# Output projection moved behind the full-array products of a turn, and VectorE's steps reordered, in a linear-attention stage on 8 cores

## The chip, the cores and the metric

One Trainium2 chip, eight cores, all running the same program. Time is device microseconds (us) of the slowest core. TensorE (PE), VectorE (DVE), ScalarE (ACT), GpSimd (POOL) and SyncE (SP) each work through their own list of instructions in order and wait for each other through semaphores.

## What is computed

Four layers on x of shape (1, 4096, 256), each `x = x + f(layernorm(x))` or close to it: a linear attention with a second-order Taylor feature map, a feed-forward layer with FP4 rounding, a state-space layer, and softmax attention with eight experts. The change touches only the first. Cut to what matters:

```python
q, k, v = x @ Wq.T, x @ Wk.T, x @ Wv.T            # 16 heads, q and k of 16, v of 64 columns
qf, kf = taylor_exp(q), taylor_exp(k)             # [1, x, x*x], 273 features
for each chunk of 128 rows:
    attn = (qi @ ki.T) * mask
    num = attn @ vi + qi @ S
    den = attn.sum(-1) + qi @ z
    yi = num / (den + EPS)
    S, z = S + ki.T @ vi, z + ki.sum()
return y @ Wo.T
```

## The kernel before

`taylor_attention` (L204) is the first stage. Every core runs all of it: 4096 rows in `NT` = 32 tiles of 128. Only later stages split work over cores, so this stage is the same on each core.

The stage is software-pipelined. A **turn** i works on tile i, and on tiles before and behind it by fixed lags. `TURN` (L292) is the order of a turn as PE and ACT follow it; each entry is a kind, a lag and a part. `ORDER` spells it out for all turns. The kinds, with the lines of their matmuls:

- `sc` scores of tile i+1, in two halves (L748, half the rows of the array, "64*128" in the profile);
- `out` outputs of tile i, in two halves: 16 products with the masked weights `pk`, 16 with the state `S` (L113, half the columns, "128*64"), 8 with the state `SB` (L780, quarters, "64*64");
- `p` the output projection of tile i-1: 24 full-array products, three for each of 8 pieces, because each operand is split in a high and a rest part (L104 to L106, 256 columns);
- `jn` the new state of tile i, in three parts (L113, and L800 with "128*32");
- `a` differences of queries (L731, "64*128"), `bk`/`bq` transposes of keys and queries (L717), `qk` and `v` projections of tile i+3 (L104 to L106, 512 columns, full array), `yT` transposes of the output (L810), `xT` transposes of the input of tile i+4 (L691).

Kinds in `READ` write to `ring`, three PSUM banks handed round in that same order; each waits until the item three places earlier (`BEFORE`) has been read. `out` writes `ob` and `jn` writes `jn`, one buffer each: the next `out` waits until VectorE has made `y` of the one before (`y_done`), the next `jn` until VectorE has added the last one to the state (`s_done`).

VectorE has its own hand-written order, `STEPS` (L519), entries of step, lag and part. The steps that matter: `sum_keys` (L446), `products` (L453), `sum_products` (L459), `take_opposite` (L466), which make the key features of tile i+1; `scale` (L479, L482, L486), the quotient `y`; `add_state` (L505); `keep_causal` (L472), which masks `pk`; `rest_of_x` (L407), `rest_of_keys` (L422), `rest_of_queries` (L414), `rest_of_y` (L428), the rest parts that full-precision products need; `add` (L512, L514), which adds the projection to x and takes statistics of the sum; `norm` (L435). In turns 4 to 21, one of 18 pieces of the next layer's weights is rounded as well: `scale_piece` (L870 to L878) behind `take_opposite`, then a product on POOL (L882), then `round_piece` (L886 to L897) behind `norm`, then POOL again (L901, L907). In turns 0 to 2 statistics of later tiles stand in their place, with `other_variances` at the end of turn 2. In the last turn, 31, `sum_variances` follows `add` of tile 30, ACT takes the root (L183) ahead of its part of `yT` of tile 31, and `sum_inverses` follows.

Of the kernel before, what the change touches and what calls it, by code (L numbers as in the profile page):

```python
# [18 lines left out]
NT = T // P  # L19
# [178 lines left out]
def negative_shift(dve, g, t0, t1):  # L198

    dve.scalar_tensor_tensor(g.shift[:, t0:t1], g.mean[:, t0:t1], -1.0, g.rstd[:, t0:t1], ALU.mult, ALU.mult  # L200
                             ).then_inc(g.shifted, 1)


def taylor_attention(nc, g, a, quantized):  # L204
# [37 lines left out]
    with Scope(nc, "tay") as st:  # L242
# [22 lines left out]
        yT = Halves(st, "yT", [P, KY, P])  # L265
        raw_o = st.sb("raw_o", [P, KY, D])
        ring = st.ps("ring", [P, 3, BLK])
        sc = st.ps("sc", [P, 2, BLK])
        ob = st.ps("ob", [P, 2, BLK])
        jn = st.ps("jn", [P, BLK])  # L270
# [18 lines left out]

        READ = {"xT": (x_rest, 1), "qk": (qk_moved, 1), "v": (v_moved, NV), "bq": (q_copied, 1), "bk": (k_rest, 1),  # L290
                "a": (a_moved, NG), "yT": (y_rest, NY), "p": (x_done, 1)}
        TURN = [("sc", 1, 0), ("out", 0, 0), ("p", -1, 0), ("jn", 0, 0), ("a", 1, 0), ("a", 1, 1),  # L292
                ("sc", 1, 1), ("out", 0, 1), ("a", 1, 2), ("a", 1, 3), ("jn", 0, 1), ("bk", 2, 0), ("bq", 2, 0),
                ("qk", 3, 0), ("v", 3, 0), ("v", 3, 1), ("jn", 0, 2), ("yT", 0, 0), ("yT", 0, 1), ("xT", 4, 0)]
        ORDER = [(kind, i + lag, part) for i in range(-4, NT + 1) for kind, lag, part in TURN
                 if 0 <= i + lag < NT and not (kind == "jn" and i + lag == NT - 1)]
        RING = [item for item in ORDER if item[0] in READ]
# [46 lines left out]
        def rest_of_weight(eng, n, done):  # L344
            w, raw, some = weights[n][0:3]
            eng.wait_ge(w_high, n + 1)
            eng.tensor_tensor(w.rest[some], raw[some], w.high[some].bitcast(F32), ALU.subtract
                              ).then_inc(done, 1)
# [23 lines left out]
        with nc.Block() as block:  # L372

            @block.sync
            def _(sp):
                load(sp, 0, FIRST)
                load_weights(sp)
                load_output_weight(sp)
                load(sp, FIRST, NT)
                transfers(sp)  # L380
                sp.wait_ge(jn_ready, NJ * (NT - 1))
                for i, sem in enumerate(g.quant_loaded):
                    some = slice(i * PER_LOAD, (i + 1) * PER_LOAD)
                    sp.dma_start(g.quant[:, some, :], quantized[some, :, :].rearrange("n p c -> p n c")
                                 ).then_inc(sem, 16)
                for n, (_, _, _, _, cols) in enumerate(weight_pieces()):
                    if cols % P:

                        sp.wait_ge(g.quant_loaded[n // PER_LOAD], 16)
                        sp.dma_start(g.quant[:, n, cols:D], quantized[n, :, cols - FR:cols]  # L390
                                     ).then_inc(g.quant_loaded[n // PER_LOAD], 16)
# [7 lines left out]
            def _(dve):  # L399
# [109 lines left out]
                def add(n):  # L509
# [5 lines left out]
                    if n == NT - 2:  # L515
                        statistics_of_sum.then_inc(last_but_one, 1)

                OF_KEYS = (sum_keys, products, sum_products, take_opposite)
                STEPS = [(sum_keys, 1, ()), (products, 1, ()), (sum_products, 1, ()), (rest_of_x, 3, ()),  # L519
                         (take_opposite, 1, ()), (scale, 0, (0,)), (add, -1, ()),  # L520
                         (keep_causal, 1, (0,)), (add_state, 0, (0,)), (norm, 4, ()), (scale, 0, (1,)),
                         (add_state, 0, (1,)), (rest_of_keys, 2, ()), (keep_causal, 1, (1,)), (rest_of_queries, 2, ()),
                         (last_products, 3, ()), (add_state, 0, (2,)), (rest_of_y, 0, (0,)),
                         (rest_of_y, 0, (1,))]

                norm(0)
                rest_of_weight(dve, 0, w_rest)
# [6 lines left out]
                for i in range(-3, NT + 1):  # L534
                    for step, lag, part in STEPS:
                        if (step, i + lag) in ((norm, 1), (rest_of_x, 0)):
                            continue
                        if 0 <= i + lag < NT and not (step in (add_state, *OF_KEYS) and i + lag == NT - 1):
                            step(i + lag, *part)
                        if i == NT - 1 and step is add:  # L540

                            dve.wait_ge(last_but_one, 1)
                            sum_variances(dve)
                        if i == NT - 1 and step is norm:
                            sum_inverses(dve)
                            negative_shift(dve, g, 0, NT - 1)
                        if i == -3 and step is last_products:
                            rest_of_weight(dve, 3, o_rest)
                            rest_of_weight(dve, 4, o_rest)
                        if i == -2 and step is norm:  # L550
                            statistics(dve, FIRST, SECOND)
                        if i == -1 and step is norm:
                            dve.wait_ge(six_done, SECOND)
                            second_variances(dve)
                        if i == 0 and step is sum_products:
                            second_inverses(dve)
                        if i >= 0 and step is norm:

                            if i < TURNS:
                                t0 = SECOND + i * PER_TURN  # L560
                                statistics(dve, t0, t0 + PER_GAP)
                            if i == TURNS:
                                other_inverses(dve)
                            round_piece(dve, i - TURNS - 1)
                        if 0 <= i < TURNS and step is last_products:
                            t0 = SECOND + i * PER_TURN
                            statistics(dve, t0 + PER_GAP, t0 + PER_TURN)
                            if i == TURNS - 1:
                                dve.wait_ge(six_done, NT)
                                other_variances(dve)  # L570
                        if step is take_opposite:
                            scale_piece(dve, i - TURNS - 1)
# [1674 lines left out]
def softmax_attention(nc, g, k_parts, q_parts):  # L2247
# [6 lines left out]
    SLOTS = 4  # L2254
    STEPS = NT // TPB
    LOADS = 2 * ROW_TILES * len(QSLOT)
# [8 lines left out]

    maxima = [[] for _ in range(H * STEPS)]
    small = [[] for _ in range(H * STEPS)]
    first = []
    for h in range(H):
        for u in range(MAXIMA):  # L2270
            s = h * STEPS - LEAD + u * STEPS // MAXIMA
            (first if s < 0 else maxima[s]).append(("max", h, u // PAIRS, u % PAIRS))
        s = (h + 1) * STEPS - LEAD
        (first if s < 0 else small[s]).append(("turn", h))
# [621 lines left out]
def build(nc, a, out):  # L2896
# [5 lines left out]
    with Scope(nc, "all") as st:  # L2902
# [8 lines left out]
        with Scope(nc, "x") as xs:  # L2911
# [3 lines left out]
            zs = xs.enter_context(Scope(nc, "z"))  # L2915
            g.quant = zs.enter_context(nc.sbuf_tensor("z_quant", [P, len(weight_pieces()), D], F32, side="right"))
            taylor_attention(nc, g, a, quantized)
            load_projections(nc, g, a, xs)
            ws = xs.enter_context(Scope(nc, "w"))
# [75 lines left out]
```

## Time and profile before

| | us |
|---|---|
| runs | 1656.91, 1663.00, 1701.74 (median 1663.0) |
| the profiled execution, its own time | 1660.11 |
| its span, slowest core (core 7) | 1658.4 |
| spans of the other cores | 1650.2 to 1655.9 |
| granted TensorE clock of the cores | 0.971 to 0.977 |

Over the whole span PE is busy 1566.6 us (94%), DVE 1329.5 us (80%), ACT 969.5 us (58%), POOL 394.8 us (24%). In the profile, PEld is the weight load that overlaps PE. A merged row of a timeline gives the start of a run of like instructions and the time to the end of the last; ends of matmuls are modelled, so starts are what to compare. Busy time of a pipelined engine includes overlap: what a step costs is best read from its start to the next start.

### The profile page before, as it was taken

To read this page: it belongs to the slowest core of one execution; us is meant where nothing else is said; L and a number is where in the kernel's file an instruction comes from. 1 tells how busy PE (TensorE), PEld (TensorE's weight loads), DVE (VectorE), ACT (ScalarE), POOL (GpSimd) and SP (SyncE) were. 2 spreads that over 40 slices of the span, in tenths; PEclk is the share of its full clock that TensorE was granted. 3 is DMA by queue.
4 is the path that set the end of the run, shared out by engine and by line. 5 is a ranking of instruction groups with operands and counts; after the bars stand their busy time and mean duration, and the time that the engine had idled before them with its cause. 6 is when DMAs were issued, how large, how long until landed. Compare 5 with 4: busy or idle time off the path is not lost. (4 is left out here: it accounts for less than half of the span.)

```text
span 1658.4 us, 42293 instructions; the slowest of 8 cores (1650.2 to 1658.4 us)
## 1 busy us (share of the span) xinstructions
PE 1566.6 (94%) x17798; PEld 1176.2 (71%) x17798; DVE 1329.5 (80%) x2209; ACT 969.5 (58%) x1391; POOL 394.8 (24%) x338
## 2 busy tenths in 40 slices
PE   6999999999999999799999799997978999999987
PEld 4888888888888888689999667775853444444443
DVE  6988888888887777678887567778777999999927
ACT  5444444444444444488776556654733787777871
POOL 1000000000000000299997466545000000000001
PEclk9999999999999999999999999998986999999999
DMA  5000000000000000400000000000353333344000
GB/s 170 2 3 15 15 14 15 15 14 15 15 11 2 2 2 3 110 1 1 1 1 1 23 1 1 1 1 1 126 152 51 56 62 62 62 62 66 2 2 13
DMA packets 34284, 48.58 MB, mean 29 GB/s; under 512 B 7288, under 2 KB 25472, under 8 KB 32640
## 3 DMA queue, kind: packets, MB, share of 16 engines
q1 hardware_dynamic: 34096, 45.86, 12.3%
q8 instruction: 143, 2.34, 0.6%
q14 instruction: 45, 0.37, 0.1%
HBM read 32.28 MB, written 12.32 MB: 27 GB/s over the span
## 5 line engine op out<-in xcount | busy, mean ns | idle before, releaser
L2411 DVE TENSOR_REDUCE soft_pm<-soft_ring 128x1 f32<-128x1024 f32 x256 | 310.5, 1223 | 28.0 <-PE soft_ring L2475 19.8
L2397 ACT ACTIVATE x_X<-soft_ring 128x1024 f32<-128x1024 f32 x256 | 262.1, 1025 | 100.9 <-PE soft_ring L2485 98.1
L632 ACT ACTIVATE tay_qaT<-tay_ring 128x512 f32<-128x512 f32 x128 | 69.5, 595 | 187.3 <-PE tay_ring L731 187.3
L2512 PE MATMUL soft_acc<-x_X,x_V 128*32 128x256 f32 x2048 | 164.7, 394 | 1.7 <-ACT x_X L2397 0.8
L642 ACT ACTIVATE tay_pk<-tay_sc 128x1024 f32<-128x1024 f32 x64 | 65.6, 1025 | 67.5 <-PE tay_ob L113 67.2
L882 POOL TENSOR_TENSOR tay_piece<-tay_piece,tay_inv 128x256 f32<-128x256 f32 (+1 forms) x18 | 11.0, 609 | 358.8 <-DVE tay_inv L878 358.8
L2485 PE MATMUL soft_ring<-soft_q,soft_k 50*128 50x512 f32 x384 | 96.1, 497 | 0.0
L2475 PE MATMUL soft_ring<-soft_k,soft_q 48*128 48x512 f32 x384 | 89.0, 462 | 1.9 <-DVE soft_pm L2411 1.9
L505 DVE SCALAR_TENSOR_TENSOR tay_S<-tay_jn,tay_count,tay_S 128x455 f32<-128x455 f32 (+1 forms) x90 | 51.9, 576 | 48.5 <-PE tay_jn L800 34.2
L2512 PEld LDWEIGHTS soft_acc<-x_X,x_V 128*32 128x32 f32 x2048 | 40.5, 108 | 67.7 <-issue 60.7
L113 PEld LDWEIGHTS tay_jn<-tay_vt,z_quant 128*64 128x64 f32 x1984 | 65.5, 137 | 27.0 <-issue 23.0
L2485 PEld LDWEIGHTS soft_ring<-soft_q,soft_k 50*128 50x128 f32 x384 | 35.7, 183 | 61.3 <-issue 38.7
L113 PE MATMUL tay_jn<-tay_vt,z_quant 128*64 128x65 f32 x1984 | 78.2, 226 | 0.9 <-DVE tay_S L505 0.9
L472 DVE SCALAR_TENSOR_TENSOR tay_pk<-tay_pk,tay_mask 128x1024 f32<-128x1024 f32 x64 | 77.6, 1212 | 0.5 <-ACT tay_pk L642 0.5
L104 PE MATMUL tay_ring<-tay_wo_high,tay_yT_high 128*128 128x256 f32 x256 | 75.8, 296 | 0.1
L1158 POOL TENSOR_TENSOR ffn_v<-ffn_v,ffn_e 128x960 f32<-128x960 f32 (+2 forms) x37 | 73.4, 1985 | 6.7 <-DVE ffn_v L1153 6.7
L113 PE MATMUL tay_ob<-tay_vt,tay_pk 128*64 128x65 f32 x2048 | 73.8, 224 | 0.7 <-issue 0.7
L2374 POOL TENSOR_TENSOR x_U<-x_U,x_be 128x1024 f32<-128x1024 f32 x1 | 2.4, 2382 | 300.0 <-DMA x_g<-in_g 300.0
L105 PE MATMUL tay_ring<-tay_wo_rest,tay_yT_high 128*128 128x256 f32 x256 | 72.4, 283 | 0.0
L106 PE MATMUL tay_ring<-tay_wo_high,tay_yT_rest 128*128 128x256 f32 x256 | 71.9, 281 | 0.0
L113 PEld LDWEIGHTS tay_ob<-tay_vt,tay_pk 128*64 128x64 f32 x2048 | 65.0, 137 | 9.4 <-issue 1.0
L113 PE MATMUL tay_ob<-tay_S,tay_qaT 128*64 128x65 f32 x1984 | 68.6, 221 | 1.0 <-DVE tay_SB L505 0.9
(423 smaller groups left out, 4665.8 us busy)
## 6 DMA issues: line engine op xcount, KB each, us to landing
soft_k<-k SPq DMA_DIRECT2D x72, 128.0 KB, 4.1
k<-x_parts SPq DMA_DIRECT2D x16, 512.0 KB, 3.9
x_X<-in_x SPq DMA_DIRECT2D x3, 1024.0 KB, 14.6
quantized<-tay_piece SPq DMA_DIRECT2D x18, 128.0 KB, 1.7
z_quant<-quantized SPq DMA_DIRECT2D x6, 384.0 KB, 8.7
soft_q<-q SPq DMA_DIRECT2D x72, 32.0 KB, 3.8
x_k<-k SPq DMA_DIRECT2D x18, 128.0 KB, 4.0
x_we<-in_We SPq DMA_DIRECT2D x8, 256.0 KB
```

Of the source, the lines that this page charges most:

```text
L104: pe.matmul(out, a_high, b_high, start=start, stop=False)
L105: pe.matmul(out, a_high, b_rest, start=False, stop=False)
L106: return pe.matmul(out, a_rest, b_high, start=False, stop=stop)
L113: last = pe.matmul(out[c:c + COLUMN_TILE], lhsT[:, c:c + COLUMN_TILE], rhs, start=start, stop=stop, skip_group_check=True)
L472: dve.scalar_tensor_tensor(p, p, 1.0, mask[:, :].unsqueeze(1).to_broadcast([P, HALF, P]), ALU.add, ALU.mult).then_inc(masked, 1)
L632: act.activation(own[:, :, r * PAIR:r * PAIR + PAIR, :], ring[:, BANK["a", n, part], :].rearrange("p (j c t) -> p j c t", j=2, t=P), ACT.S ...
L1158: self.done(pool.tensor_tensor(self.flat(self.w.v), self.flat(self.w.v), self.flat(self.w.e2), ALU.subtract))
L2397: act.activation(pk[:, t % 2, 2 * half:2 * half + 2, :], ring[:, SLOT["sc", t, half], :, :], ACT.Exp).then_inc(exp_done, 1)
L2411: dve.tensor_reduce(pm[h % 2][:, qt, kb:kb + 1], ring[:, SLOT["max", h, qt, kb], :, :], axis=AX.XY, op=ALU.max).then_inc(max_done, 1)
L2475: last = pe.matmul(to[:, r, :], qst[i][rows, qt * P:qt * P + P], kst[i][rows, kb * BLK:kb * BLK + BLK], start=True, stop=True)
L2485: last = pe.matmul(to[:, r, :], kst[h % SLOTS][rows, key:key + P], qst[h % SLOTS][rows, :], start=True, stop=True)
L2512: last = pe.matmul(acc[h % 2][CG * j:CG * j + CG, QUERIES[part]], g.V[:, tile, h, :], pk[:, t % 2, j, QUERIES[part]], start=s == 0 and par ...
```

## The change

In `TURN`, `("p", -1, 0)` moves from behind the first `out` to behind the two `v`, ahead of the third `jn`. The order of the ring's banks follows. In `STEPS`, `products`, the first `scale` and the first `add_state` go to the front, `sum_keys` behind them; `add` goes from behind the first `scale` to behind `last_products`; the second `scale` goes behind `rest_of_keys`; `rest_of_queries` goes ahead of the second `keep_causal`. `sum_inverses` of the last turn goes from behind `norm` to behind the last `rest_of_y`. No instruction is added, removed or resized.

```diff
-        TURN = [("sc", 1, 0), ("out", 0, 0), ("p", -1, 0), ("jn", 0, 0), ("a", 1, 0), ("a", 1, 1),
+        TURN = [("sc", 1, 0), ("out", 0, 0), ("jn", 0, 0), ("a", 1, 0), ("a", 1, 1),
                 ("sc", 1, 1), ("out", 0, 1), ("a", 1, 2), ("a", 1, 3), ("jn", 0, 1), ("bk", 2, 0), ("bq", 2, 0),
-                ("qk", 3, 0), ("v", 3, 0), ("v", 3, 1), ("jn", 0, 2), ("yT", 0, 0), ("yT", 0, 1), ("xT", 4, 0)]
+                ("qk", 3, 0), ("v", 3, 0), ("v", 3, 1), ("p", -1, 0), ("jn", 0, 2), ("yT", 0, 0), ("yT", 0, 1),
+                ("xT", 4, 0)]
...
-                STEPS = [(sum_keys, 1, ()), (products, 1, ()), (sum_products, 1, ()), (rest_of_x, 3, ()),
-                         (take_opposite, 1, ()), (scale, 0, (0,)), (add, -1, ()),
-                         (keep_causal, 1, (0,)), (add_state, 0, (0,)), (norm, 4, ()), (scale, 0, (1,)),
-                         (add_state, 0, (1,)), (rest_of_keys, 2, ()), (keep_causal, 1, (1,)), (rest_of_queries, 2, ()),
-                         (last_products, 3, ()), (add_state, 0, (2,)), (rest_of_y, 0, (0,)),
-                         (rest_of_y, 0, (1,))]
+                STEPS = [(products, 1, ()), (scale, 0, (0,)), (add_state, 0, (0,)), (sum_keys, 1, ()),
+                         (sum_products, 1, ()), (rest_of_x, 3, ()), (take_opposite, 1, ()), (keep_causal, 1, (0,)),
+                         (norm, 4, ()), (add_state, 0, (1,)), (rest_of_keys, 2, ()), (scale, 0, (1,)),
+                         (rest_of_queries, 2, ()), (keep_causal, 1, (1,)), (last_products, 3, ()), (add, -1, ()),
+                         (add_state, 0, (2,)), (rest_of_y, 0, (0,)), (rest_of_y, 0, (1,))]
...
-                        if i == NT - 1 and step is norm:
+                        if i == NT - 1 and step is rest_of_y and part == (1,):
                             sum_inverses(dve)
```

## Rows read from the trace of the kernel before

**Rows 1.** Busy time by stretch: us; then per engine busy (xinstructions), granted clock, DMA

```profile
24.00:620.00 596.00, 593.12 (x9867) 505.74 (x9867) 502.20 (x996) 292.81 (x502) 34.83 (x54) 1.00 0.04 12
```

**Rows 2.** Waits, 60 to 650 us: who waited for whom, total us, times, longest

```profile
PE tay_sc L748 <- DVE tay_qbT_own_rest L414: 1.6, 1, 1.6
...
PEld tay_ring L104 <- DVE tay_kbT_rest L422: 4.7, 28, 0.2
...
DVE tay_S L505 <- PE tay_jn L800: 34.2, 26, 1.3
```

**Rows 3.** Timeline of PE in turn 13: start us, length us, operation [idle before]

```profile
305.29 0.68 PE L780 MATMUL tay_ob<-tay_SB,tay_qbT 64*64 64x130 f32 x16
...
305.89 0.39 PE L104 MATMUL tay_ring<-tay_wo_high,tay_yT_high 128*128 128x256 f32 x1
...
306.12 0.28 PE L105 MATMUL tay_ring<-tay_wo_rest,tay_yT_high 128*128 128x256 f32 x1
...
308.89 1.04 PE L113 MATMUL tay_jn<-tay_vt,z_quant 128*64 128x65 f32 x28
...
311.23 1.15 PE L113 MATMUL tay_ob<-tay_vt,tay_pk 128*64 128x65 f32 x32
...
317.81 0.39 PE L104 MATMUL tay_ring<-tay_wv_high,tay_xnT_high 128*128 128x512 f32 x1
...
320.38 0.40 PE L106 MATMUL tay_ring<-tay_wv_high,tay_xnT_rest 128*128 128x512 f32 x1
320.70 0.46 PE L113 MATMUL tay_jn<-tay_vt,z_quant 128*64 128x65 f32 x8
```

**Rows 4.** Timeline of VectorE in the same turn, and the next turn's first row

```profile
304.74 0.41 DVE L446 TENSOR_REDUCE tay_ksum<-tay_lin 128x16 f32<-128x256 f32 x1
305.06 2.02 DVE L453 TENSOR_TENSOR z_quant<-tay_lin 128x1792 f32<-128x1792 f32 x1
...
308.82 0.10 DVE L479 TENSOR_SCALAR tay_den<-tay_ob 128x8 f32<-128x8 f32 x1
...
309.20 0.69 DVE L486 TENSOR_TENSOR tay_y<-tay_ob,tay_rec 128x512 f32<-128x512 f32 x1
309.81 0.41 DVE L512 TENSOR_TENSOR x_X<-x_X,tay_ring 128x256 f32<-128x256 f32 x1
...
310.60 1.21 DVE L472 SCALAR_TENSOR_TENSOR tay_pk<-tay_pk,tay_mask 128x1024 f32<-128x1024 f32 x1
311.72 0.68 DVE L505 SCALAR_TENSOR_TENSOR tay_S<-tay_jn,tay_count,tay_S 128x455 f32<-128x455 f32 x1
...
313.29 0.43 DVE L897 SCALAR_TENSOR_TENSOR tay_piece<-tay_piece,tay_unit 128x256 f32<-128x256 f32 x1
...
316.89 0.75 DVE L422 SCALAR_TENSOR_TENSOR tay_kbT_rest<-tay_ring,tay_count,tay_kbT_high 128x512 fp32r<-128x512 f32 x1 [0.61 <-ACT tay_kbT_high L623]
...
325.30 0.41 DVE L446 TENSOR_REDUCE tay_ksum<-tay_lin 128x16 f32<-128x256 f32 x1
```

**Rows 5.** Timelines of POOL and VectorE: a weight piece's product; a later overlap

```profile
308.98 0.62 POOL L882 TENSOR_TENSOR tay_piece<-tay_piece,tay_inv 128x256 f32<-128x256 f32 x1 [14.34 <-DVE tay_inv L878]
...
692.84 0.73 POOL L1158 TENSOR_TENSOR ffn_v<-ffn_v,ffn_e 128x256 f32<-128x256 f32 x1 [1.71 <-DVE ffn_v L1153]
...
692.99 0.60 DVE L174 TENSOR_TENSOR ffn_ln_a<-all_six 128x1 f32<-128x1 f32 x1
693.62 0.16 DVE L175 TENSOR_TENSOR ffn_ln_a<-ffn_ln_a 128x1 f32<-128x1 f32 x1
```

**Rows 6.** The stage's end: waits of PE, 645 to 684 us, then two timeline rows

```profile
PE tay_ob L780 <- issue: 2.2, 1, 2.2
...
PE tay_jn L113 <- DVE tay_S L505: 0.9, 1, 0.9
...
671.78 0.42 DVE L512 TENSOR_TENSOR x_X<-x_X,tay_ring 128x256 f32<-128x256 f32 x1 [1.84 <-PE tay_ring L106]
...
674.34 0.23 ACT L183 ACTIVATE tay_ln_a<-tay_ln_v 128x31 f32<-128x31 f32 x1 [8.02 <-DVE tay_ln_v L179]
```

## The prediction, made before the changed kernel was run

> **What bounds the kernel now.** I read the share of each engine by stretch first. In the steady part of the stage TensorE is busy 593.1 of 596.0 us at the full granted clock (2.4 GHz), VectorE 502.2, ScalarE 292.8 [rows 1]. The reader should see that nothing but TensorE's own list can set the time there, so I looked next at who makes it wait. In 590 us, one row has it waiting for VectorE, 1.6 us and once; its weight loads wait 28 times, 0.17 us each, for `rest_of_keys` [rows 2]. That last row matters: it is the one place where TensorE arrives at a semaphore just as it is set. Last I read one turn instruction by instruction, TensorE's [rows 3] and VectorE's [rows 4]. From `sum_keys` of one turn to that of the next is 325.30 - 304.74 = 20.56 us, and VectorE idles in it before `rest_of_keys` (0.61) and before the third state part (34.2 us over 26 turns, 1.3 each) [rows 2, 4].
>
> So the change can give time only by shortening TensorE's list, and can cost time only by letting VectorE arrive later than TensorE.
>
> **TensorE's part.** No matmul is removed. What differs is how often the shape of the array changes between neighbours. Before, from the start of the L780 run to the projection is 305.89 - 305.29 = 0.60 us, from there to `jn` 308.89 - 305.89 = 3.00, and from the last product of `v` to `jn` 320.70 - 320.38 = 0.32: 3.92 in all [rows 3]. Inside the projection the first step takes 0.23, the other 23 (3.00 - 0.23) / 23 = 0.12 each; the products of `v` follow each other by (320.38 - 317.81) / 11 = 0.23 [rows 3]. After the change: L780 to `jn`, 0.60 as its exit to `p` takes; last product of `v` to the projection, 0.23, as they are both full-array; the projection to `jn` without its dear first step, 3.00 - 0.11 = 2.89. Sum 3.72. One change of shape fewer, 0.20 us per turn. The exit from L780 into `jn` does not occur in the trace: at the low end it takes all of the 0.20 and the gain is 0; at the high end it costs nothing beyond L780's own length, which may add another 0.1. I take 0.20, since the exit depends in [rows 3] on what is left more than on what is entered. It counts in the 29 turns 1 to 29, which have full-array work before the third `jn`: 29 x 0.20 = 5.8 us (bounds 0 and 8.7).
>
> The Trainium skill says it in one rule (TensorEngine Tiling (Array Packing), Key Properties): changing the tiling mode, not just the tile, drains the engine. The trace agrees as to direction, with 0.32 where 0.23 would do; the size above is the rows' alone.
>
> **VectorE's part: is it in time?** Everything on TensorE between the first `out` and `v` now comes 0.60 + 3.00 - 0.60 = 3.00 us earlier against the start of a turn. So each of VectorE's answers in that stretch is due 3.00 us earlier, and the work ahead of it had to be rearranged. I go through the dues.
>
> - The quotient: the second `out` starts at 311.23, and needs the first `y`. Before, `y` ended at 309.20 + 0.69 = 309.89. Now it is due at 308.23. VectorE starts its list where `sum_keys` stood, 304.74; `products` takes 2.02, `scale` 309.89 - 308.82 = 1.07: ready at 307.83, with 0.40 to spare [rows 3, 4]. Left behind `sum_keys`, features and piece as before, it would be 1.7 late: that is why it must go in front.
> - The keys: `rest_of_keys` started at 316.89 at the moment ScalarE had its half, and TensorE took it at once (317.64 to 317.81) [rows 2 to 4]. There was no slack in TensorE; now it is due to start at 313.89. VectorE's unbroken run before it was 304.74 to 313.29 + 0.43 = 313.72, or 8.98. From it goes `add`, 310.60 - 309.81 = 0.79, and the second `add_state` joins, 0.69; the second `scale` has been put behind. 8.98 - 0.79 + 0.69 = 8.88, so it is ready at 313.62: 0.27 to spare [rows 4]. This holds for the 18 turns with a weight piece; others carry less there.
> - `add` with its statistics, 0.79, goes where VectorE idled 1.3 ahead of the third state part [rows 2]. It waits for the projection, which now ends just before that `jn`. By the time `jn` takes, 0.32 + about 1 us, it is done, and the ring bank it releases is wanted by `xT` only behind `yT`. Cost nothing; if that cover were gone, the third state part would be late by up to 0.79, and the first `out` of the next turn stands behind it.
> - The ring: three places ahead of `p` now stands `qk`, read by ScalarE under `v`; `xT` waits for `add` as above; `a`, `bk`, `bq` move with TensorE and keep their distances. Nothing there. No DMA is issued by a moved step; SP's next piece starts when POOL ends, earlier than before.
>
> **POOL against the mask product.** Behind L878 stood `scale`, which reads PSUM, and POOL's product L882 ran beside it at 308.98 in 0.62 us. Now `keep_causal`, 1.21 us [rows 4], stands there, and both of its operands lie in SBUF, as do those of L882. The trace shows what such a pair can do, the other way round: L174, a VectorE product of one column with both operands in SBUF, took 0.60 us while POOL's L1158 ran, where its like L175 right behind took 0.16; it ended 0.02 us after L1158 [rows 5]. If POOL's product must wait for `keep_causal` to end, it is done 1.21 + 0.62 = 1.83 us after it began; `round_piece` without a wait would come 1.21 + 0.40 (`norm`, as long as `add`'s 0.41) less overlaps, some 1.45 after. So `round_piece` and `rest_of_keys` come 0.4 later, where 0.27 are to spare: 0.13 us of stall in each of 18 turns, 2.3 us. At the other bound POOL is not held, 0. I take 1.0, in between, as the rows show only the mirror case.
>
> The Trainium skill (SBUF — State Buffer, "SBUF: two separate sides") has it as an exclusive lock: whichever of the two starts first holds the pair for its whole instruction. By that rule the sum takes the 2.3 and not the 1.0. The 0.60 of L174 agrees; for a POOL product behind VectorE no row above speaks.
>
> **The ends of the stage.** In turn 29 there is no `qk` and `v`, and TensorE waits 1.6 for the queries [rows 2]; in turn 30, 0.9 between the second and third `jn` for the state [rows 6]. The projection now stands in both gaps: up to 2.5 gained. But VectorE then meets `add`, masks and queries in another order and gives some back; I take 1.5 (0 to 2.5). In turn 31 `add` of tile 30 comes after both `out`, and ScalarE's root waits for it ahead of `yT`: from `add` to the end of the root is 674.34 + 0.23 - 671.78 = 2.8 us [rows 6], which lay beside the second `out` and now lies on the path, partly beside the transposes. I take a loss of 1.5 (0 to 2.8). TensorE's 2.2 us stop without a cause there [rows 6] I leave as it is. Turns 0 to 3, where statistics fill VectorE, I leave at 0.
>
> **Sum.** -5.8 + 1.0 - 1.5 + 1.5 = -4.8 us. The profiled execution took 1660.1 us, of which 1658.4 is its span; so 1655.3, which I call 1655. The runs' median is 1663.0, with 1656.9 the lowest, so the own time stands in their middle and a repeat may fall 3 us to either side.
>
> **The rivals.**
> 1. *Forecast*, one drain per turn is saved, VectorE in time or nearly: gains of 3 to 9 us, 1651 to 1657. Chance 0.60.
> 2. *The keys are late.* The wait that takes the place of the drain: POOL held by the mask product, or another 0.4 us that VectorE's list turns out longer, since waits on its own semaphores no longer have other work between (`sum_products` now directly follows `sum_keys`). 0.27 is little for it; against it, the forecast already exposes the longest path. At 0.2 us of stall per piece turn, 18 x 0.2 = 3.6 comes back in place of the 1.0, 1658; at 0.35 it is 6.3 and 1661. I give it 1657 to 1661. Chance 0.22.
> 3. *Slower: the quotient is late.* One place: the second `out` behind `y`, 0.40 to spare. It decides from 0.6 us later than I sum, because then the stall equals the 0.20 saved, in all turns. At 1.0 us later it is 0.6 of stall less 0.2, times 31 = 12 us, 1672. For it: `products` is the longest single step of VectorE and stands in front; against it: 304.74 + 2.02 + 1.07 are plain rows of what runs back to back. Chance 0.10.
> 4. *It does not do what it says*: the drain is a price of leaving a quarter-array run for anything else, `jn` pays it with what `p` saved, and only the ends move: 1660. Chance 0.08.
>
> **How the numbers follow.** The range takes in the forecast, rivals 2 and 4, and 3 us of spread of repeats beyond them: 1651 - 4 = 1647 to 1661 + 3 = 1664; rival 3 is left out. About 2% (33 us) is what a measurement of this kernel can tell from no change. Slower by that needs over a microsecond of stall in every turn, beyond rival 3: 0.04. Faster by that has no source in TensorE's list, with 0.30 per turn as its bound: 0.03. Within 2%: 0.93.
>
> **What would show each step.** The turn, `sum_keys` or `products` to the next, goes from 20.56 to 20.36 in turns 22 to 28, and to between 20.36 and 20.49 in 4 to 21; if 20.36 in both, POOL is not held. L780's start to `jn` reads 0.60, the last product of `v` to the projection 0.23, the projection to `jn` 2.89. TensorE's waits for `rest_of_keys` show the stall of rival 2, those for `y` (L486) that of rival 3. L882 should read longer than 0.62, or start later behind L878, if held. VectorE should lose its 1.3 us ahead of the third state part. The waits of 1.6 and 0.9 at the end should shrink, and ScalarE's L183 be followed at once by `yT`. The prediction is wrong if a turn is longer than 20.56, or shorter than 20.2.

## The result, and the profile after

| | before | after |
|---|---|---|
| median of 19 runs, us | 1663.12 | 1656.82 |
| lowest, us | 1656.91 | 1653.88 |
| span of the profiled execution, us | 1658.4 | 1652.2 |
| spans of the other cores, us | 1650.2 to 1655.9 | 1645.8 to 1650.7 |

The ratio is 0.9975, 95% interval 0.9964 to 0.9986: about 4 us faster (2 to 6). A second series on another occasion gave 0.9969 (0.9951 to 0.9987). That is far below 2%, but neither interval reaches 1. (In both series some runs fell into a slower state of the chip and reach 1800 us; the medians hold them, the ratios leave them out.)

Two stretches of TensorE's timeline, averaged over the eight cores, say where it is. Turns 1 to 27, from the transposes of x of tile 4 to those of tile 31, took 556.37 us before and take 551.13 after. From there to the first instruction of TensorE in the next stage: 73.02 before, 73.71 after. So 5.2 us come from the turns and some 0.7 go back at the stage's end. The turns agree within 0.3 us from core to core, far better than whole runs do, so the experiments below are read by them. The end does not: it is 71.6 to 75.5 us long on the cores before and 71.3 to 75.1 after, so the 0.7 by itself is within the scatter; its largest parts, taken up further below, are alike on all cores.

TensorE in turn 13 of the changed kernel, on its slowest core (core 4), to be held against [rows 3]; start us, length us:

```profile
301.87 0.68 PE L780 MATMUL tay_ob<-tay_SB,tay_qbT 64*64 64x130 f32 x16
302.48 1.04 PE L113 MATMUL tay_jn<-tay_vt,z_quant 128*64 128x65 f32 x28
...
304.81 1.15 PE L113 MATMUL tay_ob<-tay_vt,tay_pk 128*64 128x65 f32 x32
...
313.96 0.39 PE L106 MATMUL tay_ring<-tay_wv_high,tay_xnT_rest 128*128 128x512 f32 x1
314.19 0.28 PE L104 MATMUL tay_ring<-tay_wo_high,tay_yT_high 128*128 128x256 f32 x1
314.31 0.28 PE L105 MATMUL tay_ring<-tay_wo_rest,tay_yT_high 128*128 128x256 f32 x1
...
317.08 0.45 PE L113 MATMUL tay_jn<-tay_vt,z_quant 128*64 128x65 f32 x8
```

L780 to `jn` 0.61, `v` to the projection 0.23, projection to `jn` 2.89: 3.73 where [rows 3] sum to 3.92. VectorE on the same core, against [rows 4]:

```profile
301.33 2.02 DVE L454 TENSOR_TENSOR z_quant<-tay_lin 128x1792 f32<-128x1792 f32 x1
...
303.69 0.69 DVE L487 TENSOR_TENSOR tay_y<-tay_ob,tay_rec 128x512 f32<-128x512 f32 x1
...
307.17 1.16 DVE L473 SCALAR_TENSOR_TENSOR tay_pk<-tay_pk,tay_mask 128x1024 f32<-128x1024 f32 x1
308.25 0.71 DVE L436 TENSOR_SCALAR tay_xn<-x_X,all_mean,all_rstd 128x256 f32<-128x256 f32 x1
308.88 0.28 DVE L886 TENSOR_SCALAR tay_unit<-tay_piece 128x256 uint32<-128x256 uint32 x1
...
309.87 0.69 DVE L506 SCALAR_TENSOR_TENSOR tay_S<-tay_jn,tay_count,tay_S 128x455 f32<-128x455 f32 x1
310.48 0.75 DVE L423 SCALAR_TENSOR_TENSOR tay_kbT_rest<-tay_ring,tay_count,tay_kbT_high 128x512 fp32r<-128x512 f32 x1
...
317.19 0.42 DVE L513 TENSOR_TENSOR x_X<-x_X,tay_ring 128x256 f32<-128x256 f32 x1 [1.97 <-PE tay_ring L106]
...
321.68 2.02 DVE L454 TENSOR_TENSOR z_quant<-tay_lin 128x1792 f32<-128x1792 f32 x1
```

One turn is 321.68 - 301.33 = 20.35 us. From turn 4 on all turns but one are 20.35 to 20.40 long, on all cores; turn 6 has 20.56 (experiment 6). `y` is ready at 304.38, 0.43 ahead of the second `out`. `rest_of_keys` now follows `add_state` without a gap; in [rows 4] it had 0.61 idle ahead of it. All idle time has gone to one place, ahead of `add`. POOL's product beside the mask product, in POOL's timeline, against [rows 5]:

```profile
307.34 1.47 POOL L882 TENSOR_TENSOR tay_piece<-tay_piece,tay_inv 128x256 f32<-128x256 f32 x1 [16.21 <-DVE tay_inv L878]
```

It took 1.47 us in place of 0.62. The stage's end, against [rows 6]: TensorE's waits between 630 and 684 us, with total in us, times and longest.

```profile
PE tay_ring L104 <- DVE tay_yT_rest L429: 3.3, 1, 3.3
PE tay_ob L113 <- issue: 1.3, 1, 1.3
...
PE tay_ob L113 <- DVE tay_SB L506: 1.2, 2, 0.9
```

The waits of 1.6 (for the queries) and 0.9 (for `jn`) are gone, one of 0.9 for `SB` has come, and one of 3.3 stands ahead of the very last projection, whose `rest_of_y` comes late. For the 1.3 named "issue" the trace names nobody, but the timelines of VectorE and TensorE in turn 31 do:

```profile
660.58 0.69 DVE L487 TENSOR_TENSOR tay_y<-tay_ob,tay_rec 128x512 f32<-128x512 f32 x1
```

```profile
659.39 0.68 PE L780 MATMUL tay_ob<-tay_SB,tay_qbT 64*64 64x130 f32 x16
661.37 1.15 PE L113 MATMUL tay_ob<-tay_vt,tay_pk 128*64 128x65 f32 x32 [1.29 <-issue]
```

The second `out` waits for `y` of the first (`y_done`), and `y` ends at 660.58 + 0.69 = 661.27, 0.10 ahead of it. Turn 31 has no `jn` and no scores: before, the projection was all that stood between its two `out` and hid the quotient; now nothing does. From the L780 run to the second `out` it takes 1.97 us on every core.

### The profile page after: what moved, and what is told of

It reads as the page before. It is cut to its first block and busy times, and to the rows that moved or that the text cites. A ratio compares the mean times of both kernels' runs of the same rounds, so it can differ in the third digit from the quotient of the medians.

```text
span 1652.2 us, 42292 instructions; the slowest of 8 cores (1645.8 to 1652.2 us)
## 1 busy us (share of the span) xinstructions
PE 1559.8 (94%) x17798; PEld 1177.2 (71%) x17798; DVE 1334.7 (81%) x2209; ACT 970.0 (59%) x1391; POOL 410.2 (25%) x338
## 5 line engine op out<-in xcount | busy, mean ns | idle before, releaser
L882 POOL TENSOR_TENSOR tay_piece<-tay_piece,tay_inv 128x256 f32<-128x256 f32 (+1 forms) x18 | 26.2, 1457 | 391.4 <-DVE tay_inv L878 391.4
L649 ACT ACTIVATE tay_yT_high<-tay_ring 128x512 fp32r<-128x512 f32 x64 | 34.8, 595 | 110.0 <-PE tay_ring L810 110.0
L113 PE MATMUL tay_jn<-tay_vt,z_quant 128*64 128x65 f32 x1984 | 78.3, 226 | 0.0
```

Source lines behind the costliest of these rows:

```text
L113: last = pe.matmul(out[c:c + COLUMN_TILE], lhsT[:, c:c + COLUMN_TILE], rhs, start=start, stop=stop, skip_group_check=True)
```

## The experiments

Each is the changed kernel with one edit, and the diffs are against it. A turn's length is the distance from one `xT` to the next.

**1. Is it the number of shape changes, or the place?** Two further places for the projection, both ahead of `v`.

First between the differences and the second `jn` (the second part of the diff is `STEPS`, with `add` behind `norm`):

```diff
-                ("sc", 1, 1), ("out", 0, 1), ("a", 1, 2), ("a", 1, 3), ("jn", 0, 1), ("bk", 2, 0), ("bq", 2, 0),
-                ("qk", 3, 0), ("v", 3, 0), ("v", 3, 1), ("p", -1, 0), ("jn", 0, 2), ("yT", 0, 0), ("yT", 0, 1),
+                ("sc", 1, 1), ("out", 0, 1), ("a", 1, 2), ("a", 1, 3), ("p", -1, 0), ("jn", 0, 1), ("bk", 2, 0),
+                ("bq", 2, 0), ("qk", 3, 0), ("v", 3, 0), ("v", 3, 1), ("jn", 0, 2), ("yT", 0, 0), ("yT", 0, 1),
...
-                         (norm, 4, ()), (add_state, 0, (1,)), (rest_of_keys, 2, ()), (scale, 0, (1,)),
-                         (rest_of_queries, 2, ()), (keep_causal, 1, (1,)), (last_products, 3, ()), (add, -1, ()),
+                         (norm, 4, ()), (add, -1, ()), (add_state, 0, (1,)), (rest_of_keys, 2, ()), (scale, 0, (1,)),
+                         (rest_of_queries, 2, ()), (keep_causal, 1, (1,)), (last_products, 3, ()),
```

Then between that `jn` and the transposes of keys and queries, with `add` behind the second `add_state`:

```diff
-                ("sc", 1, 1), ("out", 0, 1), ("a", 1, 2), ("a", 1, 3), ("jn", 0, 1), ("bk", 2, 0), ("bq", 2, 0),
-                ("qk", 3, 0), ("v", 3, 0), ("v", 3, 1), ("p", -1, 0), ("jn", 0, 2), ("yT", 0, 0), ("yT", 0, 1),
+                ("sc", 1, 1), ("out", 0, 1), ("a", 1, 2), ("a", 1, 3), ("jn", 0, 1), ("p", -1, 0), ("bk", 2, 0),
+                ("bq", 2, 0), ("qk", 3, 0), ("v", 3, 0), ("v", 3, 1), ("jn", 0, 2), ("yT", 0, 0), ("yT", 0, 1),
```

> The changed kernel with the projection moved once more, to between the differences of queries (half-rows shape) and the second jn (half-columns shape), a place with another shape on either side; add stands behind norm, ahead of the second add_state, as the ring's new order wants it. My theory: what counts is the number of changes of shape per turn, which is now that of the kernel before: a turn of 20.55 to 20.60, and about 1660. Rival: the gain of the changed kernel comes from where the projection stands in time (behind the first out it held everything up), so any later place gives 20.37.

> As the run before, with projection and second jn exchanged: the projection now stands between that jn and the transposes of keys, which are full-array too, with the same order of the ring; add stands between the second add_state and rest_of_keys. My theory: one change of shape fewer than there, so 0.20 less per turn: 20.36 to 20.40, as in the changed kernel. Rival: only the place behind the long products of v saves it (0.32 at their end against 0.15 at the end of jn), and then the turn is 20.45 or more.

Turns from 4 on are 20.55 to 20.59 with the projection between two other shapes, and 20.41 to 20.45 beside the transposes; before 20.57 on average, changed 20.35 to 20.40. The ratios are 1.0058 (1.0035 to 1.0081) and 1.0033 (1.0023 to 1.0044), both a little slower as a whole, since turns 1 to 3 and the stage's end got longer: 78.3 and 77.5 us from tile 31's `xT` to the next stage. The rows of the first, TensorE's timeline:

```profile
313.28 0.39 PE L731 MATMUL tay_ring<-tay_qbT_own_rest,tay_differ 64*128 64x512 f32 x2
313.60 0.38 PE L104 MATMUL tay_ring<-tay_wo_high,tay_yT_high 128*128 128x256 f32 x1
...
316.60 1.04 PE L113 MATMUL tay_jn<-tay_vt,z_quant 128*64 128x65 f32 x28
317.56 1.09 PE L717 MATMUL tay_ring<-all_ident,tay_lin 128*128 128x128 f32 x8
318.41 0.47 PE L104 MATMUL tay_ring<-tay_wqk_high,tay_xnT_high 128*128 128x512 f32 x1
```

And of the second:

```profile
311.79 0.38 PE L104 MATMUL tay_ring<-tay_wo_high,tay_yT_high 128*128 128x256 f32 x1
...
314.70 1.03 PE L717 MATMUL tay_ring<-all_ident,tay_lin 128*128 128x128 f32 x8
315.49 0.48 PE L104 MATMUL tay_ring<-tay_wqk_high,tay_xnT_high 128*128 128x512 f32 x1
```

In the first, 0.32 into the projection and 3.00 through it, the dear first step included. So the place in time gives nothing and the count of changes does. Where a change is saved matters a little, 0.14 beside the transposes against 0.20 behind `v`, and the rows say why. A change costs on both sides. On the side that is left it is 0.09 in both places: `v` goes from 0.32 to 0.23 at its end, and the projection beside the transposes from 3.00 to 314.70 - 311.79 = 2.91. On the side that is entered, the projection behind `v` saves 0.11 on its first step, while the transposes behind the projection save 0.06: 318.41 - 317.56 = 0.85 against 315.49 - 314.70 = 0.79.

**2. VectorE's order with TensorE's list as before.** Here `add` stands behind the first `add_state`, as the ring needs it early there.

```diff
-        TURN = [("sc", 1, 0), ("out", 0, 0), ("jn", 0, 0), ("a", 1, 0), ("a", 1, 1),
+        TURN = [("sc", 1, 0), ("out", 0, 0), ("p", -1, 0), ("jn", 0, 0), ("a", 1, 0), ("a", 1, 1),
...
-                ("qk", 3, 0), ("v", 3, 0), ("v", 3, 1), ("p", -1, 0), ("jn", 0, 2), ("yT", 0, 0), ("yT", 0, 1),
-                ("xT", 4, 0)]
+                ("qk", 3, 0), ("v", 3, 0), ("v", 3, 1), ("jn", 0, 2), ("yT", 0, 0), ("yT", 0, 1), ("xT", 4, 0)]
...
-                STEPS = [(products, 1, ()), (scale, 0, (0,)), (add_state, 0, (0,)), (sum_keys, 1, ()),
+                STEPS = [(products, 1, ()), (scale, 0, (0,)), (add_state, 0, (0,)), (add, -1, ()), (sum_keys, 1, ()),
...
-                         (rest_of_queries, 2, ()), (keep_causal, 1, (1,)), (last_products, 3, ()), (add, -1, ()),
+                         (rest_of_queries, 2, ()), (keep_causal, 1, (1,)), (last_products, 3, ()),
```

> VectorE's new order with TURN as before (add stands behind the first add_state, as the ring needs it there). My theory: the gain is TensorE's drain alone, so turns stay at 20.56 to 20.57 and the time within 2 us of the kernel before (about 1660). Rival: VectorE's reordering is itself what gains: turns of 20.4 and 1656.

A ratio of 1.0782 (1.0761 to 1.0803), turns from 4 on of 23.4 to 26.2: neither theory. I had looked at what VectorE delivers and not at what it waits for. VectorE's timeline in one turn:

```profile
313.19 0.69 DVE L486 TENSOR_TENSOR tay_y<-tay_ob,tay_rec 128x512 f32<-128x512 f32 x1
316.09 0.69 DVE L505 SCALAR_TENSOR_TENSOR tay_S<-tay_jn,tay_count,tay_S 128x455 f32<-128x455 f32 x1 [2.20 <-PE tay_jn L113]
...
318.26 0.42 DVE L407 TENSOR_TENSOR tay_xnT_rest<-tay_ring,tay_xnT_high 128x256 fp32r<-128x256 f32 x1
```

TensorE's timeline in the same turn:

```profile
318.78 0.50 PE L730 MATMUL tay_ring<-tay_qbT_own_high,tay_differ 64*128 64x512 f32 x2 [2.75 <-issue]
```

And 100 us of it by engine, with the granted clock as the third number from the right:

```profile
300.00:400.00 100.00, 89.04 (x1422) 76.61 (x1420) 71.70 (x140) 40.70 (x70) 11.29 (x12) 0.93 0.04 12
```

With the projection in its old place the first `jn` ends 3 us later, and `add_state`, now third in the list, holds VectorE 2.20 us for it. Behind it stands `rest_of_x`, which frees the bank of `ring` that the differences (L730) want: TensorE stops 2.75 us. The granted clock, 1.00 in [rows 1], is 0.93 over these 100 us with their stops. It accounts for the spread of the turns: those that ran at 1.00 throughout are 23.4 long, those at 0.93 24.7 to 24.9, those at 0.87 26.1 to 26.2. So the order itself costs 2.8 us in a turn and the lower clock up to 2.8 more. The two halves of the change only work together.

**3. TensorE's list with VectorE's old order**, but for `add`: in its old place it would wait for a projection that stands behind products waiting for VectorE's later steps, and neither engine would go on.

```diff
-                STEPS = [(products, 1, ()), (scale, 0, (0,)), (add_state, 0, (0,)), (sum_keys, 1, ()),
-                         (sum_products, 1, ()), (rest_of_x, 3, ()), (take_opposite, 1, ()), (keep_causal, 1, (0,)),
-                         (norm, 4, ()), (add_state, 0, (1,)), (rest_of_keys, 2, ()), (scale, 0, (1,)),
-                         (rest_of_queries, 2, ()), (keep_causal, 1, (1,)), (last_products, 3, ()), (add, -1, ()),
-                         (add_state, 0, (2,)), (rest_of_y, 0, (0,)), (rest_of_y, 0, (1,))]
+                STEPS = [(sum_keys, 1, ()), (products, 1, ()), (sum_products, 1, ()), (rest_of_x, 3, ()),
+                         (take_opposite, 1, ()), (scale, 0, (0,)),
+                         (keep_causal, 1, (0,)), (add_state, 0, (0,)), (norm, 4, ()), (scale, 0, (1,)),
+                         (add_state, 0, (1,)), (rest_of_keys, 2, ()), (keep_causal, 1, (1,)), (rest_of_queries, 2, ()),
+                         (last_products, 3, ()), (add, -1, ()), (add_state, 0, (2,)), (rest_of_y, 0, (0,)),
+                         (rest_of_y, 0, (1,))]
```

> TURN as in the changed kernel, but in STEPS only add is moved (behind last_products); products, the first scale and the first add_state stay where they were. My theory: the quotient is due 3.00 us earlier, and in the old order it is ready 309.89 - 304.74 = 5.15 us behind the start of sum_keys where 3.49 is wanted; TensorE stops 1.3 to 1.6 us ahead of the second out in each of the 18 piece turns (turn 21.7 to 22.0) and about 0.8 less in turns without a piece (20.9 to 21.2). Some 27 us over the kernel before: 1680 to 1695. Rival: VectorE's order does not matter, since waits elsewhere absorb it: a turn of 20.36 and 1656.

Turns with a piece, 4 to 21, are 22.05 to 22.16 long, and 21.36 without one, so 1.8 and 1.0 longer than in the changed kernel, and a little more than expected. Turns 6 and 7 of the slowest core have 23.7, at a granted clock of 0.93; four other cores have such a pair elsewhere, three have none. The ratio is 1.0233 (1.0215 to 1.0251). TensorE's waits name the place, `out`, 26 times, 1.45 each on average:

```profile
PE tay_ob L113 <- issue: 37.7, 26, 1.7
```

**4. How much is to spare for the quotient?** `sum_keys` and `sum_products` back around `products`.

```diff
-                STEPS = [(products, 1, ()), (scale, 0, (0,)), (add_state, 0, (0,)), (sum_keys, 1, ()),
-                         (sum_products, 1, ()), (rest_of_x, 3, ()), (take_opposite, 1, ()), (keep_causal, 1, (0,)),
+                STEPS = [(sum_keys, 1, ()), (products, 1, ()), (sum_products, 1, ()), (scale, 0, (0,)), (add_state, 0, (0,)),
+                         (rest_of_x, 3, ()), (take_opposite, 1, ()), (keep_causal, 1, (0,)),
```

> The changed kernel with sum_keys and sum_products back around products, ahead of the first scale. In the changed kernel y ends at 304.38 and the second out starts at 304.81: 0.43 to spare. The two steps are 0.66 to 0.75 long. My theory: TensorE stops 0.25 to 0.35 us ahead of the second out in every turn, a turn of 20.6 to 20.7, about 8 us over the changed kernel (1664). Rival: the quotient is not what TensorE waits for (hidden slack of a semaphore's way or the 17 other steps): turn 20.37, 1656.

Turns from 4 on of 20.67 to 20.73, 0.34 longer; ratio 1.0048 (1.0029 to 1.0067). The same row of TensorE's waits appears, with 7.9 / 28 = 0.28 each:

```profile
PE tay_ob L113 <- issue: 7.9, 28, 0.8
```

0.66 to 0.75 more work and 0.34 more time: the spare was 0.3 to 0.4. The 0.43 read from the rows holds some 0.1 that TensorE needs from the end of `y` to its start, the 0.10 of turn 31 above.

**5. How much is to spare for the keys?** One more VectorE step behind `norm`, 0.34 us from start to start, in turns 4 to 27.

```diff
+                        if step is norm and TURNS < i < NT - 4:
+                            dve.bn_stats(g.six[:, i + 4, :], g.X[:, i + 4, :])
```

> The changed kernel with one more statistics step of VectorE (a repeat of one done before, with the same result, 0.35 us from start to start) behind norm in turns 4 to 27. My theory: rest_of_keys starts in the changed kernel 1.42 us behind the start of the transposes of keys, exactly as before, but now right behind add_state with no idle time: spare is zero in turns with a piece. So the turn grows by 0.30 to 0.35 in turns 4 to 21 and by 0 in 22 to 27: 6 us over the changed kernel, 1662. Rival: there is slack of 0.3 us or more left (my sum had 0.27 before POOL's part): turns stay at 20.37.

Turns 4 to 20 are 20.65 to 20.69 long, but for turn 9 with 20.89 and turn 18 with 20.35 to 20.38; turns 21 to 27, of which only the first has a piece, are 20.35 to 20.39 although they carry the step. (Turns 18 and 21 have pieces of 192 columns, not 256, and are the shortest piece turns in experiment 3 too, 22.05 against 22.15.) The ratio is 1.0017 (1.0003 to 1.0030). So 0.31 of the 0.34 comes through wherever a whole piece fills VectorE: nothing is left to spare there.

**6. Does POOL's wait matter?** `scale_piece` and `round_piece` moved away from the mask product.

```diff
-                            round_piece(dve, i - TURNS - 1)
...
-                        if step is take_opposite:
+                        if step is keep_causal and part == (0,):
                             scale_piece(dve, i - TURNS - 1)
+                        if step is scale and part == (1,):
+                            round_piece(dve, i - TURNS - 1)
```

> The changed kernel with scale_piece behind the first keep_causal and round_piece behind the second scale, so that POOL's product L882 no longer falls beside the mask product of VectorE. In the changed kernel L882 takes 1.46 us on average, against 0.61 before, and norm beside it 0.71, against 0.40. My theory: both go back (0.62 and 0.40), rest_of_keys gets about 1 us of idle time ahead of it, but TensorE did not stop for it anyhow (turn 20.37), so the stage changes by less than 0.5 us: POOL's wait is real and off the path. Rival: the wait costs something TensorE feels, spread over places; then turns fall below 20.35 or the time by over 2 us.

The product (L883 here) and `norm` in one turn, from the rows of their tiles (minimum, median, maximum ns):

```profile
L883 POOL TENSOR_TENSOR tay_piece<-tay_piece,tay_inv x1: 635/635/635, 307.9 to 307.9; 128x256 f32<-128x256 f32 x1
L902 POOL TENSOR_TENSOR tay_piece<-tay_piece,tay_unit x1: 1179/1179/1179, 312.8 to 312.8; 128x256 f32<-128x256 f32 x1
...
L436 DVE TENSOR_SCALAR tay_xn<-x_X,all_mean,all_rstd x1: 321/321/321, 307.8 to 307.8; 128x256 f32<-128x256 f32 x1
```

Both are short again, the product 0.64 and `norm` 0.32. Turns 1 to 27 take 550.98 us against 551.16 in the changed kernel run beside it, and the ratios are the same, 0.9975 (0.9959 to 0.9991) and 0.9969. The 0.2 us are one turn: turn 6, 20.56 long in the changed kernel, is 20.37 here, and all others agree within 0.02. What makes that turn special is not POOL. VectorE's waits in the changed kernel have one row for a gap between two steps of the quotient:

```profile
DVE tay_y L487 <- DVE tay_rec L483: 0.2, 1, 0.2
```

It falls in turn 6 and makes every later step 0.2 late, `rest_of_keys` too; this kernel has the same gap there and absorbs it, and in experiment 5 it falls in turn 9, the turn of 20.89. Why there is a gap is open. So POOL's hold was real, took the whole margin, and cost TensorE time only where something else came on top. It has also moved rather than gone: L902 now falls beside `rest_of_queries`, whose operands are in SBUF too, and takes 1.18 us where the piece's step took 0.75 in the changed kernel.

**7. The stage's end.** The sums of the last turn put behind the last `rest_of_y`, ScalarE's root behind its part of `yT`.

```diff
-                    if (kind, n, part) == ("yT", NT - 1, 0):
-                        sum_roots(act)
                     if kind in DO and (kind, n) != ("xT", 0):
                         DO[kind](n, part)
+                    if (kind, n, part) == ("yT", NT - 1, 1):
+                        sum_roots(act)
...
-                        if i == NT - 1 and step is add:
-                            dve.wait_ge(last_but_one, 1)
-                            sum_variances(dve)
                         if i == NT - 1 and step is rest_of_y and part == (1,):
+                            dve.wait_ge(last_but_one, 1)
+                            sum_variances(dve)
                             sum_inverses(dve)
```

> The changed kernel with the sums of the last turn taken off the path: sum_variances, ScalarE's root and sum_inverses all come behind the last rest_of_y, the root behind yT of tile 31 on ScalarE. In the changed kernel TensorE stops 3.3 us ahead of the last projection, waiting for rest_of_y, with VectorE in statistics (1.6 us) and ScalarE in the root. My theory: that stop falls to 0.5 to 1.5, the stage ends 2 to 2.8 us sooner, 1652.5 to 1654 where the changed kernel has 1656; turns unchanged. Rival: what stands ahead of the last projection is the fetch of TensorE's instructions (stops without a cause of 1.1 to 1.4 us show nearby), so the stop only moves and the stage ends within 0.5 us of where it did.

From tile 31's `xT` to the next stage: 70.65 us, averaged over the cores, against 73.51 in the changed kernel beside it (69.6 to 71.6 on the cores against 71.8 to 75.7); turns 1 to 27 the same, 551.15. The ratio is 0.9951 (0.9932 to 0.9971), whose interval overlaps that of the changed kernel, 0.9951 to 0.9987: the stretch tells them apart, the time does not. The last projection of the changed kernel, in TensorE's timeline:

```profile
672.59 0.55 PE L104 MATMUL tay_ring<-tay_wo_high,tay_yT_high 128*128 128x256 f32 x1 [3.31 <-DVE tay_yT_rest L429]
...
677.63 0.41 PE L106 MATMUL tay_ring<-tay_wo_high,tay_yT_rest 128*128 128x256 f32 x1
```

Its stretch by engine, the granted clock again third from the right:

```profile
672.00:679.30 7.30, 5.48 (x25) 5.25 (x25) 3.09 (x10) 0.24 (x2) 0.06 (x1) 0.54 0.01 2
```

The same projection in this kernel's timeline:

```profile
670.35 0.36 PE L104 MATMUL tay_ring<-tay_wo_high,tay_yT_high 128*128 128x256 f32 x1 [1.07 <-DVE tay_yT_rest L429]
...
673.14 0.28 PE L106 MATMUL tay_ring<-tay_wo_high,tay_yT_rest 128*128 128x256 f32 x1
```

The stop falls from 3.3 to 1.1, and on these cores the 24 products go from 677.63 - 672.59 = 5.0 us to 2.8: TensorE ran them at a granted clock near its lower level of 1.2 GHz there and at the upper one here. The stop alone does not decide that. Core 3 of the changed kernel, with the same stop of 3.31, in a stretch that holds all 24:

```profile
671.50 0.36 PE L104 MATMUL tay_ring<-tay_wo_high,tay_yT_high 128*128 128x256 f32 x1 [3.31 <-DVE tay_yT_rest L429]
```

```profile
671.50:674.30 2.80, 2.80 (x24) 2.80 (x24) 1.66 (x7) 0.00 (x0) 0.00 (x0) 1.00 0.03 6
```

Two of the eight cores of the changed kernel ran them like this, and five of the eight cores of the kernel before ran them at 0.53 to 0.64 in 4.1 to 4.8 us, with no stop right ahead. Over the cores they take 3.8 us before, 4.0 changed and 2.8 here, where all eight run at the upper level. Not all of that counts, as the next stage starts 2.1 us behind the last product here and 1.5 to 1.65 in the changed kernel.

Two stops without a named releaser stand ahead of it in both kernels. The one of 1.3 is the wait for the quotient shown above. The other, of up to 1.9 us, stands within the projection of tile 30 and differs from core to core, as does the 2.2 in [rows 6]. Their cause stays open.

**8. Both edits together.**

> The two edits before together: a candidate to beat both kernels. My theory: the sum of the two, turns of 20.37, end 2 to 2.8 us sooner: 1652 to 1654. Rival: no better than the changed kernel (1656).

550.95 and 70.69 us for the two stretches, ratio 0.9964 (0.9947 to 0.9982): no better than the end alone, as the first edit gives TensorE only the 0.2 us of turn 6. In the two stretches it is 3.0 us ahead of the changed kernel, as expected; in the time that does not show.

**9. The changed kernel again**, as the measure for 6 to 8.

> The changed kernel as it is, beside the others on the same chip: 0.9975 of the kernel before, turns of 20.37, as the first time. It is the measure for the three others.

0.9969 (0.9951 to 0.9987), 551.16 and 73.51 us.

## Why the prediction was right, and where not

It said 4.8 us, 1655; measured were 1656.82 and, by the ratio, about 4 (2 to 6). By TensorE's timeline, with turn 0, it is 4.3. That the sum comes so near is partly luck, as three of its terms were off in directions that cancel: POOL was put 0.8 too dear, the gain in turns 29 and 30 some 0.6 too small, the loss in turn 31 1.7 too small. By its own steps:

- **One change of shape fewer, 0.20 per turn.** The turn, 20.57 before, is 20.38 on average from turn 4 on, and the rows read as they were to read: 0.61, 0.23, 2.89. Experiment 1 shows that it is the count. Over 27 turns 5.4 us were expected and 5.2 found. That agreement needs turns 1 to 3, which I left at 0 beyond the 0.20: turn 1 is longer by 0.4, turn 3 shorter by 0.8, and they give the 0.6 of three such savings only in sum. Turn 0 is longer by 0.2.
- **The quotient, 0.40 to spare.** 0.43 in the trace; experiments 3 and 4 show its price when it is missing. Rival 3 named the right place. Its condition did not come about in the turns from 4 to 30, but TensorE stops for the quotient by 0.2 in turns 1 and 3, and by 1.3 in turn 31, a wait that the prediction does not have. The 1.7 us that I gave for the old order came out as 1.8 per piece turn.
- **The keys, 0.27 to spare before POOL's part.** The work itself came as added up. With POOL's hold nothing is left (experiment 5), yet nothing is late either, but for the 0.2 of turn 6.
- **POOL against the mask product, priced at 1.0 us (0 to 2.3).** This term was mis-sized: it cost TensorE 0 to 0.2. The mechanism is there. L882 took 1.47 instead of 0.62, 0.85 more where I had counted 1.21, and `norm` beside it 0.71 instead of 0.40, and 0.32 when apart (experiment 6). I had let POOL wait for the whole of the mask product; it was dispatched 0.17 into it and finished 0.48 behind its end, less than its own 0.62. So my test "if turns are 20.36 with and without a piece, POOL is not held" was a wrong inference: it is held, and the delay of some 0.3 fits what was to spare.
- **The ends, -1.5 and +1.5.** They summed to 0 and measured +0.7, or +1.1 with the 0.2 each that turns 28 and 29 should give. To the first `out` of turn 31, from tile 31's `xT`, it is 54.9 us before on six cores and 56.1 on two, and 52.7 after on all. Without those two savings turns 29 and 30 gain 2.1 on average (waits of 1.6 and 0.9 gone, one of 0.9 for `SB` in their place), within the 0 to 2.5. The loss in turn 31, 3.2 on average, lies outside the 0 to 2.8. What was left out of it is the quotient: 1.4 between the two `out`, as the projection no longer hides it. From the start of the last transposes to the last projection, with the stop of 3.3 for the statistics that I had foreseen, it takes 4.3 instead of 2.9, another 1.4. The last projection with its clock adds 0.3, as it ran slowly on most cores before too. Experiment 7 gets 2.9 back by moving the sums: 2.2 at the stop, the rest at the last projection, and nothing at the quotient.
- **"It does not do what it says"** falls with experiment 1. The second rival, late keys, shows in turn 6 alone.

The Trainium skill's rule on tiling modes (TensorEngine Tiling (Array Packing), Key Properties), that a change of mode drains the engine, is what the trace shows, with 0.20 us where one change is saved behind `v` and 0.14 beside transposes. The Trainium skill's rule on the shared port pair (SBUF — State Buffer, "SBUF: two separate sides"), that the later of the two is blocked until the first is done, agrees in kind: L882 grew behind a mask product with two inputs in SBUF, and shrank when parted from it. In size the measurement decides, as TensorE paid 0 to 0.2 and not the 2.3 of the sum by that rule. A full wait for the end of the mask product, 307.17 + 1.16 = 308.33, with the 0.62 behind it would make L882 308.33 + 0.62 - 307.34 = 1.61 us long; the row has 1.47.

## What to carry to other kernels

Where an engine's own list sets the time, count the changes of array shape in it and put work of one shape side by side; then go through every answer that the move makes due earlier, with its margin in the profile, and through every wait that stands in front of such an answer. A reordering on two engines is one change: either half alone cost 2 to 8% here. After a move, look at the last iteration by itself, where work that used to be covered stands on the path: here the statistics, worth 2.9 us beside the 5.2 of the move, and the quotient, 1.4, which no experiment took back.

## What was not expected

- A single saved change of shape gives 5 us in 27 turns, while runs as a whole scatter by 4 us. Single turns scatter by 0.05 us, and 27 of them in a row agree within 0.3 us over the cores: the turns in the trace decide what the time cannot.
- VectorE's order alone cost 8%. The turn grew by 3 to 6 us with stops of up to 2.75, half of the 6 by a granted clock of 0.87 in place of 1.00.
- TensorE's last 24 products took 5.0 us on one core and 2.8 on another of the same program, both behind a stop of 3.3, at the lower and the upper level of the clock.
- The trace names no releaser for the waits for the quotient, in turn 31 and in experiments 3 and 4. The semaphore in the code and the end of `y` 0.10 ahead of TensorE's start name it.
